# One head per hardware loop in the attention of a gated-delta layer, with the calls of a slot in a new order

### What does this kernel compute?

```python
h = _rmsnorm(x, norm1_w)
q = _short_conv(h @ wq, conv_q)      # 4 taps, then silu; 32 heads of 128
k = _short_conv(h @ wk, conv_k)
v = _short_conv(h @ wv, conv_v)
g = -exp(A_log) * softplus(h @ f_a @ f_b + dt_bias)
beta = sigmoid(h @ b_w)
q, k = l2norm(q) * HD ** -0.5, l2norm(k)
for t in range(S):                   # per sequence and head
    St = St * exp(g[t])
    err = k[t] @ St
    St = St + beta[t] * outer(k[t], v[t] - err)
    o[t] = q[t] @ St
og = o * sigmoid(h @ g_a @ g_b)
og = og * rsqrt(mean(og * og) + EPS) * onorm_w
x = x + og @ wo
```

### Which lines change?

Each loop turn of every engine now holds two slots (one head) in place of eight, so that the loop has 29 turns in place of 7, and 6 slots in place of 8 are unrolled behind it. The list of a slot has a new order on all five engines, and some calls stand one slot earlier or later. The calls themselves and the semaphores they wait for are the same. The list of SyncE, which issues transfers, is left out of the diff here; it is rotated in the same way.

```diff
-        HEADS_PER_LOOP = 4
+        HEADS_PER_LOOP = 1
         LOOPS = (H - 3) // HEADS_PER_LOOP
...
             def slot(h, c):
+                key_scale(h, c - 1, 3)
+                normalise(h, c - 1)
+                key_scale(h, c - 1, 4)
+                substitute(h, c - 1, 0)
+                substitute(h, c - 1, 1)
+                substitute(h, c - 1, 2)
+                key_scale(h, c - 1, 5)
+                key_scale(h, c - 1, 6)
                 expand(h, c)
                 totals(h, c)
+                key_scale(h, c, 0)
                 sum_squares(h, c)
-                key_scale(h, c, 0)
                 key_scale(h, c, 1)
-                key_scale(h, c, 2)
                 out_weights(h, c)
                 mask_beta(h, c)
-                key_scale(h, c, 3)
-                key_scale(h, c, 4)
-                normalise(h, c)
-                substitute(h, c, 0)
-                substitute(h, c, 1)
-                substitute(h, c, 2)
-                key_scale(h, c, 5)
-                key_scale(h, c, 6)
+                key_scale(h, c, 2)
             run(pool, slot)
...
             def slot(h, c):
-                merge(h, c, 0)
-                v_rows(h, c, 0)
-                merge(h, c, 1)
-                level(h, c, 0)
-                merge(h, c, 2)
+                k_rows(h, c - 1, 0)
+                level(h, c, 1)
+                merge(h, c, 3)
                 out_norm(h, c, 0)
                 out_norm(h, c, 1)
+                k_rows(h, c - 1, 1)
+                level(h, c, 2)
                 forget(h, c, 0)
-                level(h, c, 1)
                 forget(h, c, 1)
+                merge(h, c, 4)
+                level(h, c, 3)
                 project(h, c, 0, 0)
-                level(h, c, 2)
-                merge(h, c, 3)
+                merge(h, c, 5)
                 project(h, c, 0, 1)
-                level(h, c, 3)
-                merge(h, c, 4)
+                chain_w(h, c, 0)
+                level(h, c, 4)
+                v_rows(h, c, 0)
                 project(h, c, 1, 0)
-                merge(h, c, 5)
-                level(h, c, 4)
+                chain_so(h, c, 0)
                 v_rows(h, c, 1)
-                chain_w(h, c, 0)
-                chain_so(h, c, 0)
-                out_project(h, c, 0)
                 chain_k(h, c, 1)
+                level(h, c, 5)
                 chain_w(h, c, 1)
                 project(h, c, 1, 1)
+                chain_so(h, c, 1)
+                out_project(h, c, 0)
+                chain_k(h, c, 2)
+                project(h, c, 2, 0)
+                chain_w(h, c, 2)
+                project(h, c, 2, 1)
+                chain_so(h, c, 2)
                 out_project(h, c, 1)
-                level(h, c, 5)
-                chain_so(h, c, 1)
-                out_project(h, c, 2)
-                project(h, c, 2, 0)
-                chain_k(h, c, 2)
-                project(h, c, 2, 1)
-                chain_w(h, c, 2)
-                out_project(h, c, 3)
-                chain_so(h, c, 2)
+                gates(h, c, 0)
                 level(h, c, 6)
                 chain_k(h, c, 3)
-                k_rows(h, c, 0)
+                gates(h, c, 1)
                 chain_w(h, c, 3)
-                gates(h, c, 0)
-                k_rows(h, c, 1)
+                out_project(h, c, 2)
                 chain_so(h, c, 3)
-                gates(h, c, 1)
+                merge(h, c + 1, 0)
+                merge(h, c + 1, 1)
+                out_project(h, c, 3)
+                level(h, c + 1, 0)
+                merge(h, c + 1, 2)
             run(pe, slot)
...
             def slot(h, c):
-                first_scale(h, c)
-                gated(h, c)
-                merged(h, c)
-                pick(h, c, 0)
-                scale(h, c, 0)
+                scale(h, c, 1)
+                norms(h, c)
                 params(h, c)
-                norms(h, c)
+                scale(h, c, 2)
                 pick(h, c, 1)
-                scale(h, c, 1)
+                pick(h, c, 2)
                 softplus_min(h, c)
-                scale(h, c, 2)
-                pick(h, c, 2)
+                scale(h, c, 3)
+                pick(h, c, 3)
                 conv(h, c, 0, 0)
-                pick(h, c, 3)
-                scale(h, c, 3)
                 blocks16(h, c)
-                softplus_max(h, c)
                 conv(h, c, 0, 1)
                 chain_w(h, c, 0)
-                pick(h, c, 4)
+                softplus_max(h, c)
                 chain_s(h, c, 0)
                 scale(h, c, 4)
                 chain_r(h, c, 1)
+                pick(h, c, 4)
+                pick(h, c, 5)
+                chain_w(h, c, 1)
+                conv(h, c, 1, 0)
+                chain_s(h, c, 1)
+                conv(h, c, 1, 1)
+                chain_r(h, c, 2)
+                scale(h, c, 5)
                 add_output(h, c, 0)
-                conv(h, c, 1, 0)
-                chain_w(h, c, 1)
+                chain_w(h, c, 2)
+                conv(h, c, 2, 0)
                 add_output(h, c, 1)
-                conv(h, c, 1, 1)
-                add_output(h, c, 2)
-                chain_s(h, c, 1)
-                pick(h, c, 5)
-                chain_r(h, c, 2)
-                conv(h, c, 2, 0)
-                chain_w(h, c, 2)
-                scale(h, c, 5)
                 chain_s(h, c, 2)
-                add_output(h, c, 3)
                 conv(h, c, 2, 1)
                 chain_r(h, c, 3)
                 scale(h, c, 6)
                 chain_w(h, c, 3)
                 pick(h, c, 6)
+                add_output(h, c, 2)
+                first_scale(h, c + 1)
+                merged(h, c + 1)
+                add_output(h, c, 3)
+                gated(h, c + 1)
+                scale(h, c + 1, 0)
+                pick(h, c + 1, 0)
             run(dve, slot)
...
             def slot(h, c):
-                merge(h, c, 0)
-                functions(h, c, 0)
                 out_squares(h, c)
                 merge(h, c, 2)
+                merge(h, c, 1)
+                k_rows(h, c - 1, 0)
+                merge(h, c, 3)
                 out_norm(h, c)
                 forget(h, c, 0)
+                squares(h, c)
+                merge(h, c, 4)
                 tap(h, c, 0, 0)
-                merge(h, c, 1)
+                merge(h, c, 5)
+                k_rows(h, c - 1, 1)
+                tap(h, c, 0, 1)
+                forget(h, c, 1)
                 inverse_norm(h, c)
-                merge(h, c, 3)
-                forget(h, c, 1)
-                tap(h, c, 0, 1)
-                merge(h, c, 4)
                 v_rows(h, c, 0)
-                merge(h, c, 5)
                 forget(h, c, 2)
-                v_rows(h, c, 1)
                 functions(h, c, 1)
                 silu(h, c, 0, 0)
                 tap(h, c, 1, 0)
+                v_rows(h, c, 1)
                 silu(h, c, 0, 1)
                 tap(h, c, 1, 1)
                 silu(h, c, 1, 0)
                 tap(h, c, 2, 0)
                 spread(h, c, 0)
                 spread(h, c, 1)
-                squares(h, c)
                 silu(h, c, 1, 1)
                 tap(h, c, 2, 1)
                 silu(h, c, 2, 0)
                 silu(h, c, 2, 1)
-                k_rows(h, c, 0)
                 functions(h, c, 2)
                 gates(h, c, 0)
-                k_rows(h, c, 1)
+                gates(h, c, 1)
+                merge(h, c + 1, 0)
                 spread(h, c, 2)
-                gates(h, c, 1)
+                functions(h, c + 1, 0)
             run(act, slot)
```

More of the change, by code:

```diff
@@ L428, in slot @@
             def slot(h, c):
[L429 to L434, removed]
-                load_gb(h, c)
-                load_w(h, c, 1)
-                load_w(h, c, 2)
+                load_gb(h, c)
+                blocks_out(h, c + 1)
+                blocks_in(h, c + 1)
+                load_w(h, c + 1, 1)
+                inverse_out(h, c + 1, 0)
+                inverse_out(h, c + 1, 1)
                 load_wo(h, c)
-                load_w(h, c, 0)
+                inverse_in(h, c + 1)
+                load_w(h, c + 1, 2)
+                load_fb(h, c + 1)
+                load_w(h, c + 1, 0)
             run(sp, slot)
```

### What does the profiler show before the change?

The page is one execution under the profiler, slowest core; times in us unless marked ns, Lnnn a source line. Parts: engine busy times, 40 slices in busy tenths (PEclk is TensorE's granted clock), DMA queues, the critical chain, the costliest instruction groups (busy, mean ns, idle before and its releaser), DMA issues. The chain is left out here.

```text
span 4483.3 us, 138805 instructions
## 1 busy us (share of the span) xinstructions
PE 4019.5 (90%) x54784; PEld 2715.9 (61%) x54784; DVE 2980.3 (66%) x4666; ACT 2283.3 (51%) x4011; POOL 2004.0 (45%) x3243
## 2 busy tenths in 40 slices
PE   4799989998999999989989998999986878999999
PEld 2566666666666666666666666666664445565555
DVE  3788887887888788878878877888883132222222
ACT  2566666666666666666666666666663111111110
POOL 0556665665665556655666665566662000000000
PEclk8899999999999999999999999999997888999999
DMA  1000010000000000000000000000000001000000
GB/s 32 14 16 16 18 21 15 16 16 16 17 16 16 16 16 16 18 19 18 16 16 15 18 16 16 16 17 17 19 13 5 28 19 38 19 14 23 19 14 19
DMA packets 292776, 79.60 MB, mean 18 GB/s; under 512 B 224736, under 2 KB 286496, under 8 KB 292128
## 3 DMA queue, kind: packets, MB, share of 16 engines
q1 hardware_dynamic: 292128, 70.63, 7.5%
HBM read 55.91 MB, written 14.68 MB: 16 GB/s over the span
## 5 line engine op out<-in xcount | busy, mean ns | idle before, releaser
L1008 DVE SCALAR_TENSOR_TENSOR y<-PJ,par,y 128x509 f32<-128x509 f32 (+2 forms) x1152 | 859.0, 746 | 33.7 <-ACT y L1252 6.6
L472 POOL TENSOR_TENSOR kq<-kq,tot 128x512 f32<-128x512 f32 x384 | 439.3, 1144 | 940.5 <-PE SC L657 692.0
L927 DVE TENSOR_TENSOR kq<-kq,tot 128x1024 f32<-128x1024 f32 x384 | 620.2, 1615 | 60.9 <-PE SC L657 56.5
L1252 ACT ACTIVATE y<-PJ,par 128x512 f32<-128x512 f32 x384 | 263.9, 687 | 553.0 <-PE PJ L614 539.5
L657 PEld LDWEIGHTS SC<-kq 128*32 128x32 f32 x20480 | 372.3, 113 | 226.0 <-issue 173.7
L657 PE MATMUL SC<-kq 128*32 128x128 f32 x20480 | 442.2, 238 | 60.0 <-issue 46.9
L1603 ACT ACTIVATE e_act_g<-PJ 128x512 f32<-128x512 f32 x144 | 86.1, 598 | 648.5 <-PE PJ L1563 648.5
L1619 DVE TENSOR_TENSOR e_mid<-e_act_g,SC 128x512 f32<-128x512 f32 x144 | 99.0, 688 | 396.9 <-PE SC L1563 351.6
L823 PE MATMUL MI<-wop,og 128*128 128x256 f32 x1024 | 274.6, 391 | 38.5 <-POOL og L511 36.2
L498 POOL TENSOR_TENSOR xs<-xs,pr 64x15 f32<-64x15 f32 (+7 forms) x960 | 271.1, 282 | 75.2
L495 POOL TENSOR_TENSOR pr<-lb,xs 64x15 f32<-64x15 f32 (+7 forms) x960 | 250.8, 261 | 79.0 <-DMA lb<-a_dram 3.5
(11 more groups left out here) (203 smaller groups left out, 8408.7 us busy)
## 6 DMA issues: line engine op xcount, KB each, us to landing
xmc<-x_dram SPq DMA_DIRECT2D x128, 64.0 KB, 2.5
e_up<-in_L_ffn_expert_gate_up SPq DMA_DIRECT2D x16, 512.0 KB, 4.6
w_k<-in_L_attn_wk SPq DMA_DIRECT2D x32, 128.0 KB, 3.5
w_q<-in_L_attn_wq SPq DMA_DIRECT2D x32, 128.0 KB, 2.8
w_v<-in_L_attn_wv SPq DMA_DIRECT2D x32, 128.0 KB, 2.5
wo<-in_L_attn_wo SPq DMA_DIRECT2D x32, 128.0 KB, 2.2
a_dram<-c16b SPq DMA_DIRECT2D x64, 64.0 KB, 2.9
lb<-a_dram SPq DMA_DIRECT2D x64, 64.0 KB, 2.1
```

What stands on the lines that cost most here:

```text
L472: pool.tensor_tensor(kv[:, :, 0, :], kv[:, :, 0, :], bc(up, m), ALU.mult).then_inc(kr_step, 1)
L927: dve.tensor_tensor(qv, qv, low.unsqueeze(1).unsqueeze(3).to_broadcast([128, 2, nb, m]), ALU.mult).then_inc(kq_step, 1)
L1008: dve.scalar_tensor_tensor(out=y[u][:, s:], in0=PJ[u][:, 0:S - s], scalar=par[:, TAPS * x + j:TAPS * x + j + 1], in1=y[u][:, s:], op0=ALU. ...
L1252: act.activation(y[u][:, :], PJ[u][:, :], ACT.Copy, scale=par[:, TAPS * x + 3:TAPS * x + 4]).then_inc(tap_ready, 1)
```

### What were the times without the change?

| | before |
|---|---|
| median of runs | 4480.38 us |
| the profiled execution, its own time | 4485.05 us |
| the profiled execution, span | 4483.3 us |
| mean granted TensorE clock | 0.964 |
| TensorE matmuls busy | 4019.5 us (90%) |
| VectorE busy | 2980.3 us (66%) |
| ScalarE busy | 2283.3 us (51%) |
| GpSimd busy | 2004.0 us (45%) |
| attention at its steady pace, 712 to 1144 us: TensorE / VectorE / ScalarE / GpSimd busy | 394.14 / 356.14 / 281.31 / 262.90 us of 432 |

### What was expected?

The prediction took TensorE to set the pace, busy about 394 of 432 us, so that only idle time and loop turns counted. It summed 4480 - 90 + 170 + 70 - 80 = 4550 us, range 4450 to 4640 us.

### Did it help?

Change in run time: +6.2%.

The kernel after takes 4758.4 us (median of 4 runs, 4743.82 to 4770.94), the kernel before 4478.99 us in the runs beside it (4476.81 to 4487.87). The ratio is 1.0619, with a 95% interval of 1.0585 to 1.0652: slower by 280 us, and outside the range of the forecast.

The account below looks back on a forecast made before the run.

Parts of the forecast that it names:

- TensorE sets the pace: Attention: TensorE busy about 394 of 432 us, so only its idle time and the loop turn's cost can matter.
- What is removed: TensorE's waits per slot for the first scaled product (1.0 us) and normalised output (0.5 us) go: 90 us over some 60 slots.
- What the order adds in waits: TensorE waits 2.2 us before level 1 and 0.6 us at the second merge product: 2.8 us a slot, 170 us.
- Twenty-two more loop turns: At loop turns, issue stalls of 2.2 and 2.15 us against an ordinary 1.15 us: about 3 us a turn, 70 us.
- 80 us taken back: At the new wait for level 1, part of the turn's stall and ordinary issue gaps should hide: 80 us less.
- The way to the other side: Issue gaps, limited by instruction supply, hide in level 1's waits; turns cost nothing beyond: near 4440 us; chance of faster 0.20.

### Why was the prediction wrong?

Main cause. The change cost 280 us, in two parts that add up. With the new order alone, four heads per loop as before, the kernel took 4618 us, 137 us more; with one head per loop alone, in the old order, it took 4626 us, 144 us more. The larger cost is TensorE's clock: of the 258 us between the two profiled executions 162 us are the same matmuls taking longer, at a mean granted clock of 0.919 in place of 0.964, and 97 us are idle time. For the order the clock is nearly all (114 us of busy time, 25 us of idle time); for the further loop turns it is the smaller half (60 us busy, 81 us idle). About 100 us of useless matmuls, put into the new wait so that TensorE did not idle there, brought the new order with four heads per loop from 4618 us back to 4477 us, level with the kernel before (ratio 1.0001, 0.999 to 1.0011).

The forecast was slower, 4550 us in a range of 4450 to 4640 us. The direction was right, the size was not: 4758 us lies outside. Step by step:

- *TensorE sets the pace, so the change can only act through its idle time and through what a loop turn costs.* **This is the step that failed.** Every term of the sum was a wait or a stall, and the time of the matmuls themselves was put at nothing. It grew by 162 us. As a sum of idle time alone the forecast was close, 70 us against 97 us measured. That is in part luck: the order added 25 us of idle time where 80 us were counted, and the 80 us to be taken back at the turns did not come.
- *What is removed: a wait of 1.0 us for the first scaled product and one of 0.5 us for the normalised output, 90 us in all.* Held. Both are absent from the waits of the kernel after.
- *What the order adds in waits: 2.2 us for level 1, 0.6 us for the second merge product.* Held nearly: 1.9 us a time and 0.57 us a time. The 3.6 us that VectorE was said to need between level 0 and level 1 was the distance between the two levels in the kernel before, where a gate product still ran until level 1 began; in the kernel after it is 3.17 us. But the price of the wait is in the busy time, 114 us, for which the sum had no term. In the slot looked at, TensorE stood idle for about 2 us twice within some 9 us (around the merge products, and ahead of level 1), each time the granted clock fell from 1.00 to 0.50, and the products behind it took 3.6 us in place of 2.0, 2.08 in place of 1.03, and 2.46 in place of 1.95. In the old order two norm products, a gate product and a merge covered the same picking and scaling, and the clock stood at 1.00 through the ordinary slots looked at.
- *Twenty-two more loop turns at about 3 us, 70 us.* Mis-sized, by the same missing term. They measured 6.6 us a turn, 144 us; seven more turns measured 6.0 us a turn. The forecast had read the idle time of the two stalls, 2.2 and 2.15 us, less an ordinary gap of 1.15 us. That held nearly: idle time grew by 81 us over 22 turns, 3.7 us a turn. The other 2.7 us a turn are again slower matmuls (60 us of busy time). The trace before showed them where its own loop turns: the clock at 0.50 for some 10 us, and level 0 at 3.64 us in place of 1.95.
- *80 us taken back, as the stalls and a part of the ordinary issue gaps should hide in the wait for level 1.* Failed for the turn. The stall does replace that wait there, 3.6 us on issue ahead of the key transpose and no wait on VectorE behind it, but it is longer than the wait, and a second gap of 1.4 us follows. The two parts of the change measured alone sum to 281 us against 280 us together, so nothing was hidden on balance. Of the ordinary gaps a part did hide: with the new order alone, those from 500 to 3400 us fell from some 129 to some 101 us.
- *The way to the other side, near 4440 us: the issue gaps are a limit of instruction supply and vanish into the new waits, and the loop turn costs nothing beyond.* Did not come. With the new order alone the gaps shrank by some 28 us, and the turns cost 144 us. The first half of it is borne out, as the next paragraphs show.

The Trainium skill, "TensorE: Matmul & The Clock Gate", Part 1, says that the throttled clock is the default, that activity releases it, and that it has two levels. The rows agree: the clock stands at 1.00 or 0.50 whenever a short stretch lies within one state, and adding activity raised the mean clock of the new order from 0.932 to 0.963.

The stalls on issue follow transfers of instructions. The traces list 16 KB transfers that the DMA table calls "instruction", one every few us; in the kernel after one landed at 1169.41 us, and the key transpose behind the loop turn began at 1171.31. From 500 to 3300 us of that kernel all 25 stalls ahead of the key transpose at a turn ended 1.75 to 1.97 us after such a landing, and all 50 gaps of over 0.8 us at the second merge product 1.2 to 1.6 us after one. With the old order and one head per loop the first stall of each of 26 turns ended 1.83 to 2.00 us after one, while the waits for VectorE's scaled product ended 0.1 to 4.9 us after one, without order. So the stalls at the turns and the ordinary issue gaps are both waits for instructions, as far as their timing tells; no run took a transfer away.

The Trainium skill, "Runtime: NRT & Kernel Launch", Instruction fetch mechanics, says that a taken branch whose target is outside the current window forces a fetch before execution goes on. The landings just ahead of the end of each stall agree with it, and so does the cost per turn, alike for bodies of two and four slots.

What stays open: why filling the wait for level 1 also kept the clock up at the output product ahead of it. Why the gaps at the merge products grew in the new order was not tried either; there two merge products now follow each other with no larger product between them.

### What carries over to other kernels?

Price a new wait of TensorE twice: its length, and the matmuls behind it at half clock. Here a wait of 2 us beside an issue gap of 2 us cost more in slower matmuls than in idle time, and the durations of known products behind a wait (1.98 or 3.60 us) show it at once. Look for the same products behind the stalls that the kernel already has. When TensorE sets the pace and has slack only in small pieces, keep a large product between a result and its use; where none is left, even useless matmuls can pay: they gained 82 us in the kernel after and 141 us in the new order with four heads per loop.

A hardware loop turn on five engines cost 6.0 to 6.6 us in this kernel. With a body of about 100 us that is 6% of the time, with one of about 400 us under 2%.

### What was not expected of the hardware?

GpSimd's product of keys with the decay took 1.50 us in every slot before and 2.57 us in every slot after, for the same operands. Its rows, before:

```profile
L472 POOL TENSOR_TENSOR kq<-kq,dec x64: 1491/1502/1516, 118.5 to 3355.8; 128x512 f32<-128x512 f32 x64
```

and after (both: least, median and longest in ns):

```profile
L472 POOL TENSOR_TENSOR kq<-kq,dec x64: 2470/2568/2577, 118.1 to 3618.2; 128x512 f32<-128x512 f32 x64
```

In the kernel before, VectorE picks from PSUM while it runs, and scales behind it:

```profile
1143.44 0.69 DVE L940 TENSOR_TENSOR comp<-SC,first 128x512 f32<-128x512 f32 x1 [3.03 <-PE SC L657]
```

```profile
1143.35 1.50 POOL L472 TENSOR_TENSOR kq<-kq,dec 128x512 f32<-128x512 f32 x1 [0.18 <-PE SC L657]
```

In the timeline after, it starts together with VectorE's scaling of queries and keys by the decay, which the new order puts first, ahead of the picks from PSUM:

```profile
1167.26 1.23 DVE L927 TENSOR_TENSOR kq<-kq,dec 128x1024 f32<-128x1024 f32 x1 [0.55 <-PE SC L657]
```

```profile
1167.28 2.57 POOL L472 TENSOR_TENSOR kq<-kq,dec 128x512 f32<-128x512 f32 x1 [4.50 <-PE SC L657]
```

The growth, 1.07 us, is nearly the 1.23 us of VectorE's instruction. The Trainium skill, "SBUF — State Buffer", SBUF: two separate sides, says that VectorE and GpSimd have a pair of ports in common, which an instruction of VectorE with two inputs in SBUF, or one of GpSimd, holds to itself until it ends; these rows agree, though no run took the overlap away. GpSimd's busy time rose from 2004.0 to 2135.8 us. It was not what set the pace: the new order with four heads per loop and the added matmuls kept that rise (2158.9 us) and came back to 4477 us.
